# A nine-layer transformer chain: zero matmuls between the real ones removed behind the first projections

**Profiler page.** One profiled execution on the slowest core, in us unless ns is written; L12 is line 12 of the kernel. 1 busy time (PEld: TensorE's weight loads), 2 busy tenths in 40 slices (PEclk: granted clock), 3 DMA queues, 4 the chain that ended last, 5 costly groups with the idle time before them and its releaser, 6 DMA issues.

```text
span 120.7 us, 2573 instructions; the slowest of 8 cores (111.2 to 120.7 us)
## 1 busy us (share of the span) xinstructions
PE 116.4 (96%) x1065; PEld 83.2 (69%) x1065; DVE 48.9 (41%) x164; ACT 44.8 (37%) x130; POOL 9.5 (8%) x19
## 2 busy tenths in 40 slices
PE   7989999999899999999999999999999999999991
PEld 4567467776477797666776777376564677999991
DVE  0346377231773114562167641743117054432131
ACT  4001150100486259182807001433104430688680
POOL 7104003100011001000001100001000001000000
PEclk9999999955999769999999999599655559999999
DMA  4879999994000000000000000000000000000000
GB/s 64 199 136 275 287 402 342 304 304 204 0 0 0 5 3 0 0 0 5 0 0 0 5 0 0 0 5 0 0 0 0 5 0 3 0 5 0 0 0 22
DMA packets 2477, 7.77 MB, mean 64 GB/s; under 512 B 537, under 2 KB 1185, under 8 KB 2209
## 3 DMA queue, kind: packets, MB, share of 16 engines
q1 hardware_dynamic: 2320, 7.54, 21.1%
q10 hardware_dynamic: 146, 0.08, 0.3%
HBM read 7.55 MB, written 0.07 MB: 63 GB/s over the span
## 4 chain that ended last, share of the span: by engine, by line
PE 91%; DMA 4%; DVE 2%; SPq 0%; issue 0%; DVEq 0%
PE ps_s L656 16%; PE ps_s L809 8%; PE ps_s L787 7%; PE ps_q L656 7%; PE ps_s L821 6%; PE ps_s L875 6%; DMA w_sb<-in_weights 4%; PE ps_k L892 3%; PE ps_q L892 3%; PE ps_y L832 3%; PE ps_y L668 3%; PE ps_q L699 3%; PE ps_s L853 3%; PE ps_k L699 2%; PE ps_s L715 2%; PE ps_y L867 2%
## 5 line engine op out<-in xcount | busy, mean ns | idle before, releaser
L656 PE MATMUL ps_s<-zeros 128*32 128x256 bf16 x148 | 24.9, 320 | 1.3 <-POOL zeros L312 0.9
L656 PEld LDWEIGHTS ps_s<-zeros 128*32 128x32 bf16 x148 | 14.7, 110 | 7.5 <-issue 0.9
L387 ACT ACTIVATE shifted<-ps_s,row_max 128x64 f32<-128x64 f32 x24 | 5.6, 315 | 25.2 <-DVE row_max L532 25.2
L532 DVE TENSOR_REDUCE row_max<-ps_s 128x4 f32<-128x256 f32 x24 | 9.2, 417 | 13.6 <-PE ps_s L787 13.5
L445 ACT ACTIVATE hid_e<-ps_s,cols_sb 128x128 f32<-128x128 f32 x32 | 11.4, 368 | 8.3 <-PE ps_s L875 6.5
L875 PE MATMUL ps_s<-feat_self,moe_sb 128*128 128x128 f32 x64 | 12.0, 277 | 0.0
L809 PE MATMUL ps_s<-ident,shifted 128*128 128x128 f32 x48 | 10.4, 328 | 0.6 <-DVE shifted L538 0.5
L395 ACT ACTIVATE probs_t<-ps_s 128x256 f32<-128x256 f32 x24 | 8.6, 385 | 5.7 <-PE ps_s L809 5.3
L787 PE MATMUL ps_s<-keys,queries 64*128 64x256 f32 x48 | 10.4, 500 | 0.0
L656 PE MATMUL ps_q<-zeros 128*32 128x256 bf16 x47 | 10.1, 316 | 0.0
L544 DVE RECIPROCAL rden<-ps_s 128x64 f32<-128x64 f32 x12 | 6.7, 557 | 7.9 <-PE ps_s L821 7.7
(11 more groups left out here) (142 smaller groups left out, 157.2 us busy)
## 6 DMA issues: line engine op xcount, KB each, us to landing
moe_sb<-in_moe_w SPq DMA_DIRECT2D x2, 2048.0 KB
mlp_sb<-in_mlp_w SPq DMA_DIRECT2D x2, 512.0 KB, 9.1
w_sb<-in_weights SPq DMA_DIRECT2D x4, 256.0 KB, 8.9
w_sb<-in_weights SPq DMA_DIRECT2D x2, 384.0 KB, 5.5
tables_sb<-in_tables SPq DMA_DIRECT2D x1, 219.0 KB, 5.2
ident<-in_identity ACTq DMA_DIRECT2D x1, 64.0 KB, 3.1
x_sb<-in_x SPq DMA_DIRECT2D x1, 64.0 KB, 3.0
ctx_sb<-in_ctx SPq DMA_DIRECT2D x1, 64.0 KB, 5.9
```

Of the source, the lines that this page charges most:

```text
L532: v.tensor_reduce(row_max[:, b], scores[b % STRIPS], AX_X, ALU.max, negate=(b == ACT_BANK)).then_inc(row_max_ready, 1)
L656: mm(bank[0:BLOCK_F, 0:WARM_N], zeros16[:, :].broadcast_to([P, BLOCK_F]), zeros16[:, :].broadcast_to([P, WARM_N]), start=True, stop=True)
```

**Old kernel.**

| what | before |
|---|---|
| time, median of 3 runs | 122.42 us (122.34 to 122.54) |
| profiled execution: span of the slowest core (core 1) | 120.7 us |
| spans of the 8 cores | 111.2 to 120.7 us |
| TensorE busy | 116.4 us, 96% of the span, 1065 matmuls |
| VectorE busy | 48.9 us, 41% |
| ScalarE busy | 44.8 us, 37% |
| TensorE in the chain that ended last | 91% |

**Task.**

```python
x = x + attn(ln(x), ln(x), causal, rope)           # sa0; 16 heads of 8
x = x + attn(ln(x), ctx, rope)                     # ca0
x = x + gelu(ln(x) @ fc1) @ fc2                    # ff0; 512 hidden
x = x + attn(ln(x), ln(ctx))                       # ca1
x = x + silu(x @ W1) @ W2                          # ff1
x[top10 tokens] = attn(x[top10 tokens], ctx)       # ca2
x = x + attn(ln(x), ln(x))                         # sa3
x = x + attn(ln(x), ln(ctx))                       # ca3
x = x + top-2 of 8 gelu experts(ln(x))             # moe
# attn: softmax(q k^T / sqrt(8)) v, then the output projection
```

**Change tried.** Eight of the nine entries of `WARM` are dropped and the first keeps two of its counts, `turn=22` and `h=7`; a missing count is read as zero. Of 195 zero matmuls 29 remain, all of them ahead of the first layer's projections. Nothing else is touched.

```diff
 WARM = {
-    "sa0": dict(turn=22, h=7, q=7, shift00=0, shift01=0, shift10=1, shift11=0, probs0=0, probs1=0, o0=5, o1=0),
-    "ca0": dict(turn=6, h=6, q=10, shift00=1, shift01=3, shift10=1, shift11=0, probs0=0, probs1=0, o0=5, o1=0),
-    "ff0": dict(turn=4, h=2),
-    "ca1": dict(turn=12, h=6, q=3, shift00=0, shift01=1, shift10=1, shift11=0, probs0=0, probs1=0, o0=5, o1=0),
-    "ff1": dict(turn=0, h=2),
-    "ca2": dict(turn=3, h=0, q=0, shift00=0, shift01=1, shift10=1, shift11=0, probs0=0, probs1=0, o0=2, o1=0),
-    "sa3": dict(turn=16, h=6, q=0, shift00=1, shift01=3, shift10=1, shift11=0, probs0=0, probs1=0, o0=5, o1=0),
-    "ca3": dict(turn=4, h=6, q=3, shift00=1, shift01=3, shift10=1, shift11=0, probs0=0, probs1=0, o0=5, o1=0),
-    "moe": dict(turn=17, h=6),
+    "sa0": dict(turn=22, h=7),
 }
...
-                for _ in range(WARM[layer][wait]):
+                for _ in range(WARM.get(layer, {}).get(wait, 0)):
```

**Effect.** Run time went up by 6.2%.

The changed kernel took 129.77 us (median of 4 runs, 128.38 to 130.54) against 122.48 us before (122.34 to 123.41). The undisturbed times give a ratio of 1.0616, 95% interval 1.0445 to 1.0786, so it is slower.

A forecast was written before the change was run, and what follows sets the result against it. The prediction took TensorE, in program order and busy 96% of the span, and its granted clock as decisive. 111.2 + 30 - 12 = 129.2 us of span, plus 1.7 us to measured time, gave 130.9 us: predicted 131, range 124 to 139.

The forecast's parts named there:

- Time at the low clock: From about 24 us to the start of the experts, on every core, mostly at the lower clock: an estimated 75 us.
- Only the two MLPs and the experts win the clock back.: Only these stages, issuing real matmuls back to back, should bring TensorE back to the full clock; no separate size given.
- Price of the low clock: Whole span: about 0.40 us lost per microsecond at the lower clock, from the slowest and fastest cores' spans, 9.5 us apart.
- my term of 30 us: Clock loss over the whole span: 0.40 x 75 = 30 us, added to 111.2 us.
- What is given back: Zero matmuls outlasting their waits no longer delay real work: 2 to 2.5 us per attention, 12 us over the kernel.
- The base: Span of 111.2 us to which the forecast added the clock loss and from which it took the excess.
- The forecast's way to the other side: Real matmuls alone hold the clock as now, only the excess goes: 110 us; chance 0.07 for faster by over 0.2%.

**Why the prediction was right, and where two terms cancelled.**

The kernel became slower because TensorE's granted clock was low for much longer. On the slowest core the low clock (half, 1.2 GHz) held for 75.7 us instead of 27.3 us, and in the changed kernel each such microsecond costs 0.34 us. Over all recorded executions no core of the changed kernel had less than 44.3 us of it, and none of the kernel before more than 34.2 us. It is not the open waits: at the full clock the third attention without zero matmuls took 10.88 us where it had taken 12.11 us with them, and at 11.4 us of low clock the same program took 14.79 us. The forecast of 131 us, range 124 to 139, held the measured 129.77 us.

Point by point:

- *Time at the low clock.* The forecast was 75 us; the slowest core had 75.7 us. The amount was right, its place and its reach were not. I had it between about 24 us and the start of the experts, on every core. On the slowest core 10.2 us of it lie in the first attention, from 11.3 us on, where TensorE had just run the value projections without a gap and was about to wait 0.8 us for a copy by ScalarE, and 8.6 us lie in the experts. On the fastest core it was 44.3 us in all, with the whole stretch from the first MLP to the fourth attention at the full clock.
- *"Only the two MLPs and the experts win the clock back."* This step failed. In the first MLP seven of eight cores were at the low clock for 3.3 to 6.8 us of 7.6 to 8.9 us; only the fastest core ran it at the full clock, in 6.17 us. On three of eight cores the second MLP and the fourth attention behind it ran at the low clock for 12.7 to 12.9 us of 14.9 us, though real matmuls stand nearly back to back there; on the other five both ran at full clock, in 10.44 us. The experts did win it back, but only after 6 to 9 us at the low clock, so they took 22.2 us (median) instead of 18.5 us.
- *Price of the low clock.* I took 0.40 us for each microsecond from two cores of the kernel before. A straight line through span against time at the low clock, over 112 core spans of the kernel before, gives 0.42; over 32 core spans of the changed kernel it gives 0.34. My reading, not shown by itself, is that part of a slowed matmul now hides in a wait. At 0.34 my term of 30 us is 0.34 x 75.7 = 26 us.
- *What is given back.* I put 12 us of excess, from six zero matmuls that took 1.39 us at the low clock beside a copy of 0.41 us; that is 0.98 us, not the "about 0.8" I wrote. The two lines are 8.3 us apart at the full clock, an extrapolation for the changed kernel. Three stages with 43 of the 166 show 2.5 us of it directly (0.87 us in the first MLP, 1.23 us in the third attention, 0.43 us in the two layers behind). At the low clock it is more: with 10.2 us at the low clock the sixth attention took 16.4 us with its 23 zero matmuls and 14.0 us without. At 44 us of low clock the two lines are 12 us apart.
- *The base.* I started from the fastest core's 111.2 us, which already holds 3.3 us of low clock. The line says 109.9 us for none.

Together: 109.9 - 8.3 + 26 = 127.6 us, measured 127.9 us; the forecast span was 129.2 us. Two errors, 4 us too much for the clock and 3.7 us too much given back, took each other out, which was luck; the 1.3 us of the base stayed. How the two share out depends on the price: at 0.42, the price in the kernel before, the clock is 31.8 us and what is given back is what is left, 14.1 us, both about 2 us above the forecast's terms. Either way the two together are 17.7 us, where the forecast had 18.

The forecast's way to the other side, that the real matmuls hold the clock alone, happened on one core for 31 us of its 116.6 us, and its three stages in there were indeed shorter than before by 2.5 us together; but the time is that of the slowest of eight.

With only the 62 zero matmuls ahead of the normalized tiles put back, the kernel took 122.74 us against 122.40 us before on the same chip (lowest times 120.86 against 119.16 us). With only the other 104 it took 129.41 us against 120.57 us (lowest times 127.14 against 119.03 us). So most of what the change lost comes back with the 62 that fill the gaps between layers, and among these the 17 ahead of the experts are worth 3 to 4 us. With those and 6 more put back alone the kernel took 126.53 us, and the experts went from 22.2 to 18.5 us, at the full clock on every core.

What stays open is why the same program keeps the clock on one core and loses it on another, and with it why these places hold the clock better than others. Putting back the 13 zero matmuls of the first attention left the clock low there on four of eight cores, and that kernel took 131.17 us. With the 37 of the third attention, the second MLP and the fourth attention left out and all others kept, it took 122.53 us against 122.40 us before on the same chip: at the full clock these stages were 1.7 us shorter, and more time at the low clock, most of it in other stages, took that back.

**What to carry to other kernels.**

Price filler matmuls in two terms: what they save at the clock (here 0.34 to 0.42 us for each microsecond at half clock) and what they cost where they outlast the wait they fill (here, by extrapolated lines, 8.3 us for 166 at the full clock, and more at the low one). Put them in the longest gaps and ahead of a long dense stretch first, and measure before adding them to short waits: here the 104 of those were worth little alone (129.41 against 129.77 us), and on top of the 62 they gained 0.3 us by the medians and 1.7 us by the lowest times. To separate clock from idling, compare cores of one execution: the same program at two clocks says what the clock costs, and two programs at the same clock say what the waits cost.

**What the runs showed of the hardware.**

- One program on eight cores in one execution spent 44 to 76 us at the low clock, and its spans differed by 11.3 us. The slowest of the eight sets the time, so a filler is worth what it does on the core that it helps least.
- The price of the low clock depends on the work. Eight 256-column score matmuls went from 1.06 to 2.01 us, nearly double; the third attention, with its waits, rose by 36% (10.88 to 14.79 us, most of it at the low clock); the experts lost 0.44 us for each microsecond (3.8 us for 8.62 us).
- All granted clocks on all eight cores, in every profiled execution, are 0.5 or 1.0. The Trainium skill, page "TensorE: Matmul & The Clock Gate", section "Seeing it yourself", tells of a third level of 13/16 once three cores of a die run dense matmuls. This case does not show it: in the kernel before each of the eight cores ran its 18.5 us of experts at 1.0, TensorE busy for 16.1 us of it on the slowest.
